# Folding the value and output weights inside the first stack, with loads in order of first use, rope tables per tile and a layer norm over four banks

### What is the reference?

```python
x = x + 0.5 * stack(layernorm(x))       # 6 layers
x = x + attention(layernorm(x))         # 4 heads, causal windows
x = x + 0.5 * stack(layernorm(x))       # the same 6 layers once more

# one layer of the stack
h = shift_tokens(x)                     # half of the columns come from the row before
q, k, v = split(h @ Wqkv)               # 16 heads of 64
q, k = rotary(l2norm(q) * q_scale), rotary(l2norm(k) * k_scale)
x = local_attention(q, k, v) @ Wo + x   # windows of 32 rows, and the window before
h = shift_tokens(x)
a, gate = split((norm(h) * g + b) @ W1 + b1)
x = (a * gelu(gate)) @ W2 + b2 + x
```

### What was edited?

The fold of a layer is cut into four pieces ("phases"), and each piece runs in a step of the first stack of its own, in the two T banks: 0 transposes the value weights, 1 and 2 make half of the products with Wo each, 3 makes the bias products, after which DVE adds the biases and scales W1 in place. Layer 0 is folded in steps 1 to 4, each later layer in steps 9 to 12 of the layer before it. One buffer each holds raw and transposed weights; w_vo and W1 are made where they are used, and stored to HBM for the second stack. POOL makes one tile's table (128x256) a step, two tiles ahead, in three buffers, in both stacks; tables are no longer stored or loaded. SP's loads stand in order of first use on several semaphores. The transposes of the layer norms at the start of either stack go to four banks, and ACT copies one half of the columns, DVE the other.

```diff
+FOLD_STEP = 9
...
+def folded_at(st):
+
+    if st.block or not st.on(0):
+        return None
+    u = st.unit(0)
+    if 1 <= u <= 4:
+        return 0, u - 1
+    layer, phase = u // TILES + 1, u % TILES - FOLD_STEP
+    return (layer, phase) if layer < DEPTH and 0 <= phase < 4 else None
...
+            sp.dma_start(ident[:], c_ident).then_inc(id_in, 16)
+            sp.dma_start(w_qk[:, 0, :], fWqkv[0][:, 0:2 * INNER]).then_inc(w0_in, 16)
+            sp.dma_start(rope[:, 0:4, :], c_rope[:, 0:4, :]).then_inc(gain_in, 16)
+            load_gain(0, 1, gain_in)
...
             for layer in range(DEPTH):
-                sp.wait_ge(vo_act, layer + 1)
-                sp.wait_ge(vo_dve, layer + 1)
+                if layer >= 1:
+                    sp.wait_ge(vo_ps, 2 * layer)
+                    load_fold(layer)
+                    if layer >= 2:
+                        sp.wait_ge(y2_ps, (layer - 1) * TILES // 2)
+                        sp.wait_ge(fold_out[layer % 2], 32 * (layer // 2))
+                    load_w1(layer)
+                    load_qk(layer)
+                sp.wait_ge(vo_sb, 2 * layer + 2)
                 sp.wait_ge(w1g_done, layer + 1)
...
+            def make_table(st, u):
+
+                wait(pool, t1_k, st.tiles(u - 3))
+                wait(pool, sw_k, st.tiles(u - 3))
+                if st.block == 0 and u == 4:
+                    pool.wait_ge(late_in, 16 * LATE_DMAS)
+                pool.tensor_tensor(table[u % 3], rope[:, u % TILES, :], qk_gain[:, u // TILES, :], ALU.mult)\
+                    .then_inc(table_ready, 1)
...
                     normalise(u, 1, add_k, rot_k)
+                    if u + 2 < UNITS:
+                        make_table(st, u + 2)
...
+            def fold(layer, phase):
+                if phase == 0:
+                    act.wait_ge(wvt_ps, layer + 1)
+                    wait(act, vo_ps, 2 * layer)
+                    act.activation(f_wvt, TT[:], ACT.Copy).then_inc(wvt_sb, 1)
+                elif phase < 3:
...
+                    act.activation(here[:, :, (phase - 1) * half:phase * half, :],
+                                   TT[:].rearrange("p (e c n) -> p e c n", e=2, n=D), ACT.Copy).then_inc(vo_sb, 1)
...
                     project(u, 0, proj_q)
+                    if folded:
+                        wait(pe, mean_t, st.tiles(u - 3))
+                        wait(pe, kt_sb, 2 * st.tiles(u - 2))
+                        fold(*folded)
...
+                if folded:
+                    fold_read(*folded)
                 if st.on(1):
                     v = u - 1
```

More of the change, by code:

```diff
@@ L382, in stack @@
[L382 to L393 removed]
+                      .then_inc(late_in, 16)
@@ L404, in _ @@
                 load_folded(layer)
-            stack(1)
+            for layer in range(2, DEPTH):
+                sp.wait_ge(y2_ps, DUOS + (layer - 1) * TILES // 2)
+                load_qk(layer)
+                load_folded(layer)
             for g in range(4):
@@ L478, in _ @@
             layer_norm_rstd(0)
-            pool.wait_ge(const_in, 16 * CONST_DMAS)
-            make_tables()
+            pool.wait_ge(gain_in, 16 * GAIN_DMAS)
+            for u in range(2):
+                make_table(Step(0, 0), u)
             steps(0, body)
@@ L487, in _ @@
             zero_blocks()
+            for u in range(2):
+                make_table(Step(0, 1), u)
             steps(1, body)
@@ L646, in fold @@
[L646 to L656 removed]
+                    dve.tensor_copy(stream[HALF:P, c0 + 1:c0 + 513], start_bank(g)[HALF:P, :]).then_inc(start_hi, 1)
@@ L658, in _, with fold_gain @@
+            def fold_gain(layer):
+                dve.wait_ge(bias_ps, layer + 1)
+                dve.tensor_scalar(w_1[:, layer % 2, :], w_1[:, layer % 2, :], ln_g[:, layer:layer + 1], None,
+                                  ALU.mult).then_inc(w1g_done, 1)
+            dve.memset(stream[:, 0:PAD], 0.0)
+            dve.memset(stream[HALF:P, PAD:PAD + 1], 0.0).then_inc(stream_in, 1)
             dve.wait_ge(x_in, 64)
+            start(0, 0)
+            dve.wait_ge(id_in, 16)
             dve.wait_ge(const_in, 16 * CONST_DMAS)
@@ L996, in fold, with fold_read @@
                             col = e * 512 + c % 4 * D
-                            last = pe.matmul(bank[:, col:col + D], f_wvt[par][r, c * P:(c + 1) * P],
-                                             f_wo[par][r, c * D:(c + 1) * D], start=True, stop=True)
+                            last = pe.matmul(TT[:, col:col + D], f_wvt[r, c * P:(c + 1) * P],
+                                             f_wo[r, c * D:(c + 1) * D], start=True, stop=True)
                     last.then_inc(vo_ps, 1)
+                else:
+                    pe.wait_ge(w1_in, 16 * (layer + 1))
+                    if layer == 0:
+                        pe.wait_ge(const_in, 16 * CONST_DMAS)
+                    for c in range(HCH):
+                        for e in range(2):
+                            off = e * HID + c * P
+                            last = pe.matmul(TT[0:CHUNK[c], c * 2 + e:c * 2 + e + 1], w_1[:, par, off:off + CHUNK[c]],
+                                             ln_b[:, layer:layer + 1], start=True, stop=True)
+                    last.then_inc(bias_ps, 1)
+            def fold_read(layer, phase):
+                if phase == 0:
+                    pe.wait_ge(wvt_sb, layer + 1)
+                elif phase < 3:
+                    pe.wait_ge(vo_sb, 2 * layer + phase)
+                else:
+                    pe.wait_ge(bias_sb, layer + 1)
             def body(st):
@@ L1148, in body @@
                     last.then_inc(scores_ps, 1)
+            pe.wait_ge(id_in, 16)
             ln_transposes(0)
[L1151 to L1159 removed]
             steps(0, body)
```

302 lines of the change are left out of this document (113 added, 189 removed).

### What did one profiled run look like?

One profiled execution on the slowest core, in us unless ns is written; L12 is line 12 of the kernel. 1 busy time (PEld: TensorE's weight loads), 2 busy tenths in 40 slices (PEclk: granted clock), 3 DMA queues, 4 the chain that ended last, 5 costly groups with the idle time before them and its releaser, 6 DMA issues. The chain is left out here.

```text
span 3596.6 us, 102655 instructions
## 1 busy us (share of the span) xinstructions
PE 3272.5 (91%) x42016; PEld 2231.6 (62%) x42016; DVE 2986.5 (83%) x5376; ACT 2523.7 (70%) x4360; POOL 2601.2 (72%) x1189
## 2 busy tenths in 40 slices
PE   1469999999999999999699699999999999999997
PEld 1336666666666666666456356666666666666665
DVE  3169999999998998997457789899899989989994
ACT  0157777778777777776267578787777777777773
POOL 2398888888888888885000498788888878888881
PEclk9589999999999999999679899999999999999998
DMA  4600001010010010000200000010010010000000
GB/s 132 242 34 9 12 8 43 8 43 8 14 37 10 11 37 14 2 2 2 98 1 2 1 14 8 14 37 9 12 37 14 8 43 8 18 33 8 2 2 13
DMA packets 41751, 94.52 MB, mean 26 GB/s; under 512 B 12614, under 2 KB 25158, under 8 KB 37446
## 3 DMA queue, kind: packets, MB, share of 16 engines
q1 hardware_dynamic: 41286, 87.95, 7.2%
HBM read 65.92 MB, written 22.02 MB: 24 GB/s over the span
## 5 line engine op out<-in xcount | busy, mean ns | idle before, releaser
L458 POOL TENSOR_TENSOR arena<-arena 128x1024 f32<-128x1024 f32 x384 | 723.1, 1905 | 360.7 <-DVE arena L556 360.6
L442 POOL TENSOR_TENSOR arena<-arena,table 128x1024 f32<-128x1024 f32 x384 | 909.7, 2369 | 68.2 <-ACT arena L785 54.2
L451 POOL TENSOR_TENSOR arena<-arena 128x1024 f32<-128x1024 f32 x384 | 906.8, 2361 | 30.9 <-DVE arena L566 1.0
L1012 PE MATMUL ps_a<-w_qk,stream 128*128 128x512 f32 x1536 | 763.2, 620 | 21.7 <-DVE arena L566 14.0
L1027 PE MATMUL ps_h<-arena,w_vo 128*128 128x256 f32 x3072 | 731.3, 381 | 6.5 <-issue 3.6
L785 ACT ACTIVATE arena<-ps_a 128x512 f32<-128x512 f32 x768 | 418.8, 601 | 397.3 <-PE ps_a L1012 341.0
L1027 PEld LDWEIGHTS ps_h<-arena,w_vo 128*128 128x128 f32 x3072 | 563.9, 191 | 81.4 <-issue 10.0
L566 DVE TENSOR_TENSOR arena<-ps_a,table 128x1024 f32<-128x1024 f32 x384 | 466.9, 1216 | 105.0 <-ACT arena L785 104.9
L572 DVE TENSOR_REDUCE arena<-arena 128x16 f32<-128x1024 f32 x384 | 462.9, 1205 | 27.3 <-ACT arena L791 27.2
L1005 PE MATMUL ps_t<-ident,arena 128*128 128x128 f32 x3072 | 402.7, 274 | 76.4 <-POOL arena L458 55.0
L1005 PEld LDWEIGHTS ps_t<-ident,arena 128*128 128x128 f32 x3072 | 353.4, 141 | 131.6 <-POOL arena L458 59.4
(11 more groups left out here) (149 smaller groups left out, 5211.3 us busy)
## 6 DMA issues: line engine op xcount, KB each, us to landing
table<-table_scr SPq DMA_DIRECT2D x44, 512.0 KB, 4.0
w_qk<-fWqkv SPq DMA_DIRECT2D x12, 1024.0 KB, 6.5
table_scr<-arena SPq DMA_DIRECT2D x20, 512.0 KB, 2.6
w_vo<-vo_scr SPq DMA_DIRECT2D x10, 1024.0 KB, 8.5
vo_scr<-arena SPq DMA_DIRECT2D x4, 1024.0 KB, 4.0
w<-w_scr SPq DMA_DIRECT2D x10, 341.0 KB, 10.1
arena<-fWqkv SPq DMA_DIRECT2D x6, 512.0 KB, 8.2
arena<-fWo SPq DMA_DIRECT2D x6, 512.0 KB, 8.6
```

Of the source, the lines that this page charges most:

```text
L442: pool.tensor_tensor(swapped.rearrange("p (c d) -> p c d", d=DH), raw[n].rearrange("p (c d) -> p c d", d=DH), tab.unsqueeze(1).to_broadcas ...
L451: pool.tensor_tensor(r, r, swapped, ALU.add).then_inc(add_s, 1)
L458: pool.tensor_tensor(r, r, rn[u % 2][:, n * HEADS:(n + 1) * HEADS].unsqueeze(2) .to_broadcast([P, HEADS, DH]), ALU.mult).then_inc(rot_s, 1)
L1012: last = pe.matmul(A[:, n * 512:(n + 1) * 512], stream[:, c0:c0 + P], w_qk[:, u // TILES % 2, off:off + 512], start=True, stop=True)
```

### What were the times without the change?

| | |
|---|---|
| median of 3 runs | 3588.6 us (3583.53 to 3592.45) |
| the profiled execution, its own time | 3598.41 us |
| its span, first to last instruction | 3596.6 us |
| mean granted TensorE clock | 0.954 |
| busy share PE / DVE / ACT / POOL | 91% / 83% / 70% / 72% |

### What was expected?

PE, 98% busy in the dense part, and set-up before POOL's first swap were taken as the limits. Terms -160, -4.8, +5, +26, -18 sum to -152, giving a median of 3437 us, own range 3420 to 3455, overall 3410 to 3472.

### Faster or slower?

New time over old: 0.9592, so faster.

The changed kernel takes 3440.1 us (median of 4 runs, 3436.1 to 3441.9) against 3586.1 us of the kernel before (median of 4 on the same chip, 3578.7 to 3592.5): a ratio of 0.9592, 95% interval 0.9571 to 0.9613, faster by 146 us. I had forecast 3437, range 3410 to 3472. The profiled execution took 3436.1 us (span 3434.3), 162.3 less than the profiled one of before. (Two profiled executions further down, those of e5 and e8, ran at a disturbed clock throughout and are left out of their medians; e9 and e11 are the same kernels again, and rows are shown from these.)

A forecast was written before the change was run, and what follows sets the result against it.

The forecast's parts named there:

- The start: Set-up before POOL's first swap: swap moves from 187.7 to 27.4 us, -160 us (bounds -163 to -148).
- The tables: One table multiply per step on POOL: 0.7 us, covered by idle time before the norm, 0 in steady steps.
- The first steps: First steps of each stack, where POOL lacks idle time: about three pay the table, +5 us in all (0 to 12).
- The folds: Steps 9 to 12 of layers 0 to 4: fold pieces cost 5.2 us a layer, +26 us (21 to 55).
- the forecast's 10 us more: Gain scalings on DVE: if all six wait for POOL or hold it up, 3447 in place of 3437.
- The table loads: SP's queue without table stores and loads: fewer PE stalls in score products, -18 us (-32 to 0).
- The second start: End of scalings to project in the second stack: four banks, ACT copying half, -4.8 us.
- POOL becomes the bound: Rival: table multiply paid in all 192 steps; 3571 at 0.7 us, 3886 at 2.34; chance 0.03, half of it slower.

The follow-up runs named there:

- e5: Changed kernel with ScalarE's copy of each fold piece placed behind its square instead of ahead of it: 3453.0 us, ratio 0.9628.
- e8: Changed kernel with the layer norm of both starts back in two banks and VectorE doing both copies: 3443.4 us, ratio 0.9607.
- e9: Changed kernel with ScalarE's fold-piece copy behind its square, run once more to read its steps: 3451.0 us, ratio 0.9624.
- e11: Changed kernel with both starts' layer norm in two banks and VectorE copying alone, run once more for its second start: 3440.5 us in one run.
- e1: Kernel before with only the per-tile tables on POOL, no table stores or loads; folds stay in set-up: 3501.9 us, ratio 0.9762.
- e4: Changed kernel, but VectorE's layer norm and POOL's first tables wait for the last parameter load, as before: 3474.9 us, ratio 0.9681.
- e2: Changed kernel with every table multiplied three times in place: 3441.3 us, ratio 0.9597.
- e10: Changed kernel with the three table buffers as a tensor of their own at the address where before's table began: 3445.7 us in one run.
- e12: Changed kernel with PE projecting tile 0's queries behind the first group of four tiles, the other groups' transposes after it: 3440.2 us, ratio 0.9592.
- e7: Changed kernel with twenty unneeded 512 KB loads in the second stack, at the instants of before's table loads: 3434.8 us, ratio 0.9588.
- e3: Changed kernel with every table multiplied five times in place: 3619.3 us, ratio 1.0089.

### Why was the prediction right?

**The start** went as worked out, with small errors that cancel: scalings 5.2 us instead of 5.9, projection behind them at 21.2 instead of 22.5, first swap 26.1 instead of 27.4. The small loads were in by 17.8, inside the 26 that I had allowed. e1 and e4, undone from either end, split the 160: 69 for tables that no longer stand in set-up, about 30 for the order of the loads, which leaves some 60 for the folds and the banks (2.8). No run took the folds alone out of set-up, so that last share is a difference.

**The tables** cost 0.73 us each (forecast 0.7) and nothing in a steady step, for the reason given: POOL's idle time ahead of the norm ends with VectorE. e2 shows this far beyond the one table. Two details of that step were wrong. The swap's 2.00 us gave POOL 0.37 twice a step, as much as the table takes, so the changed kernel by itself did not test the cover; e10, with the swap at 2.37, does: idle time 274 us instead of 361, steps 14.64 and 15.99. And the spare was not 0.5 us in the tighter step but what a pair of steps has. The cover is 3.9 us a pair, and 2.4 in e10.

**The first steps** cost 9.5 us for 5, and not for the reason given. I had priced three unhidden tables a stack; e2's two more tables do pay there (steps 1, 2 and 5 of the first stack are 1.6, 1.3 and 1.6 us longer), but the changed kernel's own do not show: the same three steps take 13.3 to 13.7 us and took 13.8 to 14.2 before (14.0 to 14.1 in e10, with the slower swap). In the first stack the growth lies in steps 3 and 4, where layer 0 is folded: 17.6 and 18.5 us in the changed kernel, and 14.0 and 16.1 in e4 with the same instructions, at a granted clock between 0.71 and 0.86 in the one (60 to 90 us) and 1.00 in the other. In the second stack, which has no folds, 3.2 of the 4.7 lie in step 2: 16.6 us at a granted clock of 0.60, against 13.5 and 13.6 at 0.74 and 0.73 in e11 and e12. So a good part of this term goes with the clock, which the forecast had left out.

**The folds** cost 23.4 for 26. PE's own 4.3 us a layer is the bulk; the measured 4.7 lies nearer to it than my 5.2. What I said of ScalarE's copy ahead of the square has no support after e9. The six gain scalings did wait for POOL. Two of them, layer 0's and layer 1's, with the POOL add that each runs into (timeline of the changed kernel):

```profile
94.16 2.36 POOL L421 TENSOR_TENSOR arena<-arena 128x1024 f32<-128x1024 f32 x1
...
95.34 1.54 DVE L633 TENSOR_SCALAR w<-w,ln_g 128x682 f32<-128x682 f32 x1
...
220.04 2.36 POOL L421 TENSOR_TENSOR arena<-arena 128x1024 f32<-128x1024 f32 x1
...
221.92 0.85 DVE L633 TENSOR_SCALAR w<-w,ln_g 128x682 f32<-128x682 f32 x1
```

One starts 1.17 us before the add's end and the other 0.47, and both end 0.37 us after it. So do all 55 gain scalings of the changed kernel and of nine experiments (0.37 to 0.38 us after the add), though they last from 0.73 to 1.95 us; in set-up, with POOL idle, they took 0.57. This is the exclusive lock of the Trainium skill ("SBUF — State Buffer", section "Who interferes with whom"), by which a tensor_scalar that uses both pairs of ports and a GpSimd operation shut each other out, and the one that comes second is blocked until the other's instruction is done. The trace agrees. What was wrong in the forecast's 10 us more is the price: a scaling waits for what is left of the add and not for a whole one, which is 0.27 us in layers 1 to 5 instead of 2.35, 1.4 of the 23.4. The wait is paid: in e10 it finds 0.84 us of the add left, lasts 0.37 longer, and step 12 of a layer takes 18.18 to 18.19 us in four layers of five, where the changed kernel's takes 17.82 to 17.90.

**The table loads** gave 19 in e1 and 21 in the changed kernel for the forecast 18, with a smaller part in the second stack (6.0), because its weight loads now meet PE in steps 23 and 71. (The seven stalls of before lengthened their steps by 30.4 us by the norms, and not by 31.7.) That loads of weights would still stall PE was in the forecast (two or three hits, 14 given back); that a lighter queue moves the hits rather than thinning them evenly was not. That PE waits there for its own instructions was a reading of mine; the late instruction packets under e7 bear it out.

**The second start** gave 4.0 for 4.8: its scalings took 6.7 us beside the memset and two tables on POOL. **POOL becomes the bound** was a rival with the right price: it was to be slower than before from 0.79 us exposed in each step, and e3, with 179/192 = 0.93, is slower by 0.9% (0.6 to 1.1).

**The sum** is in part luck. The mechanisms of the large terms held, but that the profiles, without the middle part, come within 1 us of the forecast's 152 is errors that cancel: the first steps cost 4.5 us more than forecast, the folds 2.6 less, and the missing table loads gave 2.9 more.

### What carries over to other kernels?

Idle time on an engine is spare when every stretch of it ends with the same other engine; add work in known doses until the time moves, and count the cover over a whole period of the pipeline and not over its tightest step. When set-up is moved into a stream that is bound by one engine, price it at that engine's own work (here 4.3 of 4.7 us), and expect the helpers' copies to be free only in the place where the bank is not yet wanted. Where two engines lock each other out, price the wait by what is left of the other's instruction when yours comes. Before moving an instruction forward on one engine, read on every engine that it waits for what stands in front of the thing it needs.

### What did the runs show of the hardware?

- A multiply of 128x1024 on POOL with a broadcast table of 64 took 2.00 us with the table inside the large buffer (changed kernel) and 2.37 with it in a tensor of its own (the kernel before and e10, 384 instructions each). Distance, alignment and neighbourhood changed together; which of them does it stays open.
- The middle part, same code, lasted between 358 and 372 us, from the last norm of the first stack to the first of the second, in the traces of the changed kernel and of those that differ from it elsewhere. A window of 20 us in it, of the changed kernel and then of e2 (busy us and count of PE, PEld, DVE, ACT, POOL; granted clock; DMA share; GB/s):

```profile
1692.00:1712.00 20.00, 18.32 (x208) 11.34 (x206) 13.88 (x40) 14.65 (x25) 0.00 (x0) 1.00 0.01 2
```

```profile
1701.00:1721.00 20.00, 20.00 (x189) 12.68 (x191) 10.10 (x34) 10.28 (x18) 0.00 (x0) 0.73 0.01 2
```

PE had been as busy in both just before (18.4 and 18.7 of the 20 us ahead of this window). The granted clock is then 1.00 in the one and 0.73 in the other, a mixture of its two levels, 2.4 and 1.2 GHz, and PE does fewer matmuls in it. From norm to norm it is 360 us there and 372 here: two profiles of the same code can differ by 12 us in a part where the granted clock is the difference that they show.
- A stall of 1.8 to 3.8 us ends 5 to 7.5 us after some loads are issued, always at the same place in PE's blocks of 256 instructions (13 stalls, three kernels), and so at the same steps in most kernels (step 71 of the first stack lasts 19.9 to 21.6 us in e2, e4, e7 and e9 to e12, and 16.9 in the changed kernel's profile).
- A scaling on DVE (tensor_scalar, 128x682) that starts while POOL works on a 128x1024 add ends 0.37 us after the add, 55 times of 55.
